# Adding the gate's context in PSUM by a TensorE product in each of eight steps, instead of by a ScalarE copy of a stored tile

**Profile.** How to read it: one execution, slowest core, us unless ns; L and a number is a source line. 1 busy time by engine, 2 the same in 40 slices (tenths; PEclk the granted TensorE clock), 3 DMA queues, 4 the chain that set the end, 5 groups by cost and what they waited for, 6 DMA issues and landing times.

```text
span 327.5 us, 9136 instructions; the slowest of 8 cores (324.1 to 327.5 us)
## 1 busy us (share of the span) xinstructions
PE 294.1 (90%) x3444; PEld 151.6 (46%) x3444; DVE 257.8 (79%) x514; ACT 236.5 (72%) x411; POOL 126.4 (39%) x337
## 2 busy tenths in 40 slices
PE   6998888889889998999999998899999888989983
PEld 2783443434434454455445433333545443355753
DVE  7519998589799788789997999979746888996343
ACT  3782765457889787799879771898887888888731
POOL 4674443565476145523532713113162250012122
PEclk9999999799999999999999999999999999999998
DMA  5053629011002000000460230000000000000000
GB/s 129 0 194 82 203 69 195 5 32 51 3 0 69 2 1 2 3 1 2 147 145 5 68 78 2 1 5 0 3 2 2 6 4 4 3 2 2 3 18 16
DMA packets 16050, 12.77 MB, mean 39 GB/s; under 512 B 3304, under 2 KB 15368, under 8 KB 16008
## 3 DMA queue, kind: packets, MB, share of 16 engines
q1 hardware_dynamic: 15720, 11.99, 13.5%
q10 hardware_dynamic: 288, 0.21, 0.4%
HBM read 6.83 MB, written 5.18 MB: 37 GB/s over the span
## 4 chain that ended last, share of the span: by engine, by line
PE 50%; DVE 22%; ACT 9%; issue 8%; SPq 6%; POOL 3%; DMA 2%; POOLq 0%; ACTq 0%; DVEq 0%
DVE l_negp L1061 12%; PE ps L1244 10%; PE ps L1202 6%; PE ps L1225 5%; PE ps L1754 4%; ACT l_pT L1010 4%; SPq L957 3%; PE ps L1280 3%; PE ps L1775 2%; PE ps L1361 2%; PE ps L1770 2%; PE ps L1371 2%; DVE l_negm L1061 2%; DMA w_sb<-in_w_pack 2%; PE ps L1264 2%
## 5 line engine op out<-in xcount | busy, mean ns | idle before, releaser
L1010 ACT ACTIVATE l_pT<-ps 128x1024 f32<-128x1024 f32 (+1 forms) x144 | 138.5, 975 | 27.8 <-PE ps L1225 21.1
L1061 DVE TENSOR_REDUCE l_negp<-ps 128x2 f32<-128x1024 f32 (+3 forms) x120 | 139.9, 1182 | 16.7 <-PE ps L1202 13.6
L1244 PE MATMUL ps<-l_pT,vs 128*9 128x256 f32 (+1 forms) x1408 | 83.7, 334 | 1.4 <-ACT l_pT L1010 0.6
L1202 PE MATMUL ps<-Ks,Qs 48*128 48x512 bf16 (+3 forms) x368 | 56.2, 328 | 7.0 <-DVE l_negp L1061 1.8
L1225 PE MATMUL ps<-Qs,Ks 51*128 51x256 bf16 (+1 forms) x704 | 53.3, 247 | 2.6 <-DVE l_negp L1061 1.0
L1244 PEld LDWEIGHTS ps<-l_pT,vs 128*9 128x9 f32 x1408 | 26.2, 89 | 27.2 <-issue 19.3
L1225 PEld LDWEIGHTS ps<-Qs,Ks 51*128 51x128 bf16 x704 | 23.3, 94 | 28.8 <-issue 11.8
L1202 PEld LDWEIGHTS ps<-Ks,Qs 48*128 48x128 bf16 x368 | 17.2, 93 | 41.0 <-issue 30.1
L978 POOL CAST l_mparts<-l_negm 128x8 bf16<-128x8 f32 (+1 forms) x36 | 7.0, 195 | 69.3 <-DVE l_negm L1071 60.7
L990 POOL TENSOR_SCALAR_AFFINE_SELECT l_pT<-l_pT 128x512 f32<-128x512 f32 x32 | 20.3, 637 | 28.1 <-ACT l_pT L1010 28.0
L1061 DVE TENSOR_REDUCE l_negm<-ps 128x2 f32<-128x768 f32 (+3 forms) x24 | 23.6, 1040 | 0.4 <-PE ps L1209 0.2
(11 more groups left out here) (180 smaller groups left out, 437.3 us busy)
## 6 DMA issues: line engine op xcount, KB each, us to landing
Ks<-scr_k SPq DMA_DIRECT2D x4, 288.0 KB, 5.6
scr_q<-Ks SPq DMA_DIRECT2D x2, 384.0 KB, 3.2
scr_k<-Ks SPq DMA_DIRECT2D x2, 384.0 KB, 4.1
Ks<-scr_k SPq DMA_DIRECT2D x8, 96.0 KB, 2.3
Qs<-l_mrows SPq DMA_DIRECT2D x48, 3.0 KB
Qs<-scr_q SPq DMA_DIRECT2D x6, 96.0 KB, 2.3
Qs<-scr_q SPq DMA_DIRECT2D x2, 288.0 KB, 4.6
x_tm<-in_x SPq DMA_DIRECT2D x4, 128.0 KB, 4.4
```

The lines of the kernel that those rows point to most:

```text
L1010: act.activation(dst, src, ACT.Exp, scale=SCALE).then_inc(exped, 1)
L1061: dve.tensor_reduce(dst, src, AX_X, ALU.max, negate=True).then_inc(reduced, 1)
L1202: last = pe.matmul(outs[par], Qs[s.layer][r:r + PRODUCT_ROWS, s.g * PAIRS + h2, qs:qs + P], Ks[s.layer][r:r + PRODUCT_ROWS, s.g * PAIRS + ...
L1244: last = pe.matmul(pv_ps[VCOLS * h:VCOLS * h + HD + 1, x.lo:s.nq], vs[s.layer][:, x.kt + i, s.g * GH + h, :], pT[m % PRING][:, h, i * s.nq ...
```

**Starting point.**

| | before |
|---|---|
| time, median of 3 runs (us) | 330.62 (329.64 to 330.77) |
| the profiled execution's own time (us) | 329.27 |
| its span, slowest core (all cores) (us) | 327.5 (324.1 to 327.5) |
| TensorE (PE) busy | 294.1 us, 90% |
| VectorE (DVE) busy | 257.8 us, 79% |
| ScalarE (ACT) busy | 236.5 us, 72% |
| GpSimd (POOL) busy | 126.4 us, 39% |
| chain of waits that ended last | PE 50%, DVE 22%, ACT 9%, issue 8% |

**Computes.**

```python
attn = attn @ out_w + out_b
x = x + attn
ctx = attn.reshape(b * s, d)
xs = _ln(x, g1, b1).reshape(b * s, d)
vs = jnp.zeros_like(xs)
def step(carry, _):
    xs, vs = carry
    u = jnp.tanh(ctx @ w_ctx + xs @ w_x + b_inl)
    vn = vs + DT * (u - xs - vs)
    xn_ = xs + DT * vn
    return ((xn_, vn), None)
(xs, vs), _ = jax.lax.scan(step, (xs, vs), None, length=NUM_ITERS)   # 8
```

**Change tried.** The fill becomes a product of TensorE, with the folded weight and the turned attention output `aT`, in each step of each chunk. The tile `cx`, its copy, the context's product beside `out`, and two semaphores go. `aT` moves to the part of the work tile that `cx` had, as it now has to live through all steps, and no longer shares its place with `n_tm` and `uu`. The scheduler's entries follow, and its bonuses and one constant of its rule for warming matmuls are set anew, so that the order of the other work changes too.

```diff
-MID_STEPS = (["xo", "turn_attn", "xb", "out", "scale1", "ctx", "turn1", ("fill", -1), ("lag", -1)]
+MID_STEPS = (["xo", "turn_attn", "xb", "out", "scale1", "turn1", ("fill", -1), ("lag", -1)]
...
-    ("max", "pe"): 0.197, ("key", "pe"): 0.096, ("weigh", "pe"): -0.081, ("out", "pe"): 0.338,
-    ("turn", "pe"): 0.31, ("turn", "act"): 0.467, ("turn", "sp"): 2.242, ("weigh", "act"): 0.165,
-    ("out", "dve"): 0.398, "mid": (0.347, 0.196, 0.401, 0.47), "last": (0.024, 0.3, 0.607), "first": 1.182,
-    "set": -1.45, ("of", "max"): (0, 0, 0, 0, 0, -0.034, 0, 0, 0),
-    ("of", "key"): (0, 0.096, 0, 0.006, 0, 0, 0, 0, 0)}
-AHEAD = 0.18
+    ("max", "pe"): 0.197, ("key", "pe"): 0.096, ("weigh", "pe"): -0.081, ("out", "pe"): 0.256,
+    ("turn", "pe"): 0.292, ("turn", "act"): 0.467, ("turn", "sp"): 1.751, ("weigh", "act"): 0.165,
+    ("out", "dve"): 0.398, "mid": (0.347, 0.196, 0.401, 0.47), "last": (0.078, 0.274, 0.607), "first": 1.182,
+    "set": -1.563, ("of", "max"): (0, 0, 0, 0, 0, -0.034, 0, 0, 0.002),
+    ("of", "key"): (0, 0.096, 0, 0.006, 0.174, 0, 0.165, 0, -0.067)}
+AHEAD = 0.279
...
-WINDOW_US, WARM_LEVEL, WARM_LEAST, WARM_SPARE, WARM_MOST = 3.41, 4414, 1281, 0.194, 6
+WINDOW_US, WARM_LEVEL, WARM_LEAST, WARM_SPARE, WARM_MOST = 3.41, 4088, 1281, 0.194, 6
...
-            return [("pe", 2 * product_us(w), "full"), added] if kind == "mid" else [("pe", product_us(w), "full")]
+            return [("pe", product_us(w), "full"), added] if kind == "mid" else [("pe", product_us(w), "full")]
...
         if name[0] == "fill":
-            return [("act", act_us(w, 0, True), None)]
+            return [product]
...
-    aT = n_tm = uu = [work[:, b, 0, :] for b in nb]
+    n_tm = uu = [work[:, b, 0, :] for b in nb]
...
-    cx = hT = yT = [work[:, b, 3, :] for b in nb]
+    aT = hT = yT = [work[:, b, 3, :] for b in nb]
...
-        elif name == "ctx":
-
-            act.wait_ge(x1_ready, b + 1)
-            act.activation(cx[b], other_half[b], ACT.Copy).then_inc(cx_ready, 1)
...
-        elif name[0] == "fill":
-            k = name[1]
-            if k < 0:
-                act.wait_ge(cx_ready, b + 1)
-                act.wait_ge(xs_ready, b + 1)
-            else:
-                act.wait_ge(tanhed[b % 2], iters(b, k + 1))
-            act.activation(bank[b], cx[b], ACT.Copy).then_inc(refilled[b % 2], 1)
...
-            tokens_out(pe, bank[b], aT[b], W("o0"))
-            pe.matmul(other_half[b], fold.o_ctx_and_bias_row[:, 0:P], aT[b], start=True, stop=True).then_inc(c_mm, 1)
+            tokens_out(pe, bank[b], aT[b], W("o0")).then_inc(c_mm, 1)
         elif name == "turn1":
-            pe.wait_ge(cx_ready, b + 1)
+            pe.wait_ge(x1_ready, b + 1)
             ln1.wait_scaled(pe, b)
...
-            pe.wait_ge(refilled[b % 2], iters(b, k + 1))
             pe.matmul(bank[b], wx_of[k], ring[b][k % 2], start=False, stop=True, skip_group_check=True)\
                 .then_inc(z_ready[b % 2], 1)
+        elif name[0] == "fill":
+
+            k = name[1]
+            if k < 0:
+                pe.wait_ge(xs_ready, b + 1)
+            else:
+                pe.wait_ge(tanhed[b % 2], iters(b, k + 1))
+            pe.matmul(bank[b], fold.o_ctx_and_bias_row[:, 0:P], aT[b], start=True, stop=True)
```

More of the change, by code:

```diff
@@ L416, in chunk_jobs @@
             return [turn, act2]
-        if name == "ctx":
-            return [act]
         if name == "stats3":
@@ L587, in chunk_needs @@
                 after(first[name])
-                if name == "turn1":
-                    after("ctx")
                 if name == "scale4":
@@ L1531, in middle_stage @@
     ln1, ln2, ln3, ln4 = (RowNorm(ctx, nc, norms, i, chunks) for i in range(1, 5))
-    (at_turned, aT_ready, c_mm, xo_ready, eps3_ready, x1_ready, n1_turned, xs_ready, cx_ready, xs_turned,
+    (at_turned, aT_ready, c_mm, xo_ready, eps3_ready, x1_ready, n1_turned, xs_ready, xs_turned,
      x2_ready, xb_ready, xx_ready, n2_turned, hT_ready, o_mm, x3_ready, y1_turned, y1T_ready, lin_mm, y2_turned,
      y2T_ready, own_yT_ready, own_scaled, v_mm) = (sem(n) for n in (
-         "at_turned aT_ready c_mm xo_ready eps3_ready x1_ready n1_turned xs_ready cx_ready xs_turned "
+         "at_turned aT_ready c_mm xo_ready eps3_ready x1_ready n1_turned xs_ready xs_turned "
          "x2_ready xb_ready xx_ready n2_turned hT_ready o_mm x3_ready y1_turned y1T_ready lin_mm y2_turned "
          "y2T_ready own_yT_ready own_scaled v_mm").split())
-    f_mm, gelued, z_ready, tanhed, refilled, moved, lagged = (
-        [sem(f"{n}{half}") for half in range(2)] for n in "f_mm gelued z_ready tanhed refilled moved lagged".split())
+    f_mm, gelued, z_ready, tanhed, moved, lagged = (
+        [sem(f"{n}{half}") for half in range(2)] for n in "f_mm gelued z_ready tanhed moved lagged".split())
     def ups(b, n):
```

**Predicted.** TensorE was taken as the limit from 90 to 240 us; 17.6 us of products less 9.2 us idle left 8.4 us, less 3.4 us for relief, idle closing elsewhere and order, hence 5 us more: 335.6 us, range 327.5 to 342.0 us.

**Effect.** Slower: a run takes 6.3% more time than it did.

| | before | after |
|---|---|---|
| time, median (us) | 330.66 (329.64 to 330.77) | 351.73 (349.67 the lowest) |
| ratio of the times | | 1.0627, 95% interval 1.0592 to 1.0662 |
| the profiled execution's own time (us) | 329.27 | 350.91 |
| its span, slowest core (all cores) (us) | 327.5 (324.1 to 327.5) | 348.6 (343.9 to 348.6) |
| TensorE busy, idle in the span (us) | 294.1, 33.4 | 308.7, 39.9 |

The kernel is 21.1 us slower by these medians. Idle is the span less the busy time.

A forecast was written before the change was run, and what follows sets the result against it.

The forecast's parts named there:

- TensorE is the fullest engine there and the products cost on balance: Gate's steps woven into the attention, 90 to 240 us: TensorE busy 140.8 of 150 us; at least 8 us left over.
- 17.6 us of new products: Gate's steps on TensorE: 32 fill products less four context products, 28 net at about 0.63 us each.
- TensorE's 9.2 us of idle time: TensorE's time left from 90 to 240 us, part of it waiting that can't be filled.
- 8.4 us as a surplus: Products' time over TensorE's idle time in the gate's stretch; less 3.4 us for gains elsewhere, hence 5 us.
- ScalarE's relief: Fills and context copies leave ScalarE; a tenth of 13.9 us, 1.4 us, gained where the chain of waits runs over it.
- A new order that may win one or two: The instructions' new order, counted as a possible gain of one or two us within the 3.4 us taken off.
- The loop of one chunk gets no shorter: Gate's loop: the fill ran beside VectorE's move before and does so after, so no gain per step.
- TensorE's own time: Claim that the loss is 28 net products of some 0.63 us on a TensorE queue without room, 17.6 us.

**Why the prediction was wrong.**

The main cause of the measured outcome is the order of the instructions. The change gave the fill an entry of its own in TensorE's queue, and the list scheduler laid out all engines anew around it with new constants. With the change's products made in the order of before the kernel took 337.2 us, 7.0 us over before; in its own order it took 350.9 us, 20.3 us over. So 7.0 of the 20.3 us are the fill by TensorE, and 13.3 us are the new order, the place of the fill in it included.

- **TensorE is the fullest engine there and the products cost on balance (right, but the size came out by luck).** The prediction took 17.6 us of new products, filled TensorE's 9.2 us of idle time with them, kept 8.4 us as a surplus, and 7.0 us once ScalarE's relief was taken off. Measured with the order held: 7.0 us for 28 net products. Both terms were too large, though: TensorE's busy time rose by 10.8 us (294.1 to 304.9) and its idle time fell by 3.0 us (33.4 to 30.4). The two errors cancelled. When 32 unused products were added to the kernel before and all else left, they cost 8.4 us, 0.26 us each, where a product was put at 0.63 us.
- **ScalarE's relief is small (forecast 1.4 us, measured too small to see).** The kernel with ScalarE's fills kept and the products added, and the one with the fills gone, differ by 1.4 us; four products more in the first make up 1.0 us of that, which leaves 0.4 us, less than the noise of the two.
- **"A new order that may win one or two" (the step that failed).** The new order lost 13.3 us. It was entered as a small gain, since the diff shows only constants and a changed entry, and what an order is worth can't be read from a trace of the old one. Yet the range took no loss from it at all, and that was the mistake: the order of every engine was about to be made again.
- **"The loop of one chunk gets no shorter" (nearly right, and not where the time went).** From tanh to tanh a step of the last chunk took 1.87 us before and 1.86 us after, one of the third chunk 2.09 and 1.84 us. The third chunk began its steps at 168 us in place of 146 us, and less of the attention was made beside the first two chunks: between 84 and 112 us TensorE made 104 records of its weighted sums before, and after it makes 32. The last chunk ended at 235 us in place of 221 us. With the products in the old order it was 104 records, 150 us and 229 us.
- **Where in the kernel the 13.3 us lie.** On the slowest cores about half are lost by the start of the last tanh (234.9 against 228.5 us with the products in the old order), and half behind it: from there to the end it is 113.7 us, against 106.8 us in the old order and 106.9 us before, with 1466 records of TensorE left to make in place of 1400 in both, 48 of the 66 more being weighted sums.
- **Is it ScalarE, standing 18.0 us before its tanh?** That is no sign of the new order: with the products in the old order it stands 15.2 us. Before it was 1.8 us, with the fills in the gap.
- **Was it TensorE's own time after all?** Not in the main. With the fill's product left out of the kernel after and its order kept, the time was 353.1 us; with the fill given back to ScalarE in that order 357.7 us. Both kernels were granted less clock (0.951 and 0.945 on the slowest core, 0.980 after), which can be up to 10 and 13 us of them by an estimate from clock and span. With that taken off, the products may be worth up to 6.8 us in this order, about what they cost in the old one, and the kernel with ScalarE's fills is still at least 11.3 us over before.
- **Was it that the fill stops TensorE for the tanh?** With each fill's product moved right ahead of its gate product in the new order, the time was 355.0 us, no less than the 350.9 us of after. In the order of before the same separation costs 8.7 us (345.9 against 337.2 us). So with joined products the new order costs 17.8 us and with separate ones 5.0 us; the two effects don't add up, and how much of the 13.3 us is the fill's place stays open.
- **Constants or entries?** The constants alone, in the kernel before, cost 12 us (342.7 us), of which up to 5 us are a lower clock. The entries with the constants of before took 358.0 us, more than the 350.9 us of both. So the entries make the loss and the new constants, costly elsewhere, lessen it here.

That the attention pushed out of the gate's stretch is what in the order costs is argued from the trace, by the counts above, the late third chunk and the longer end; no run put the weighted sums back into the new order. The kernel with the new constants alone keeps 104 records there, begins its third chunk at 152 us, and is slower by 12 us all the same, so an order can lose time in other ways as well, and which share belongs to each stays open.

A smaller part is the clock. On every core, TensorE of the kernel after stands 1.96 to 1.97 us for a scaled tile shortly before the first gate step. The timeline of the slowest core:

```profile
82.34 0.66 PE L1357 MATMUL ps<-ident,m_work 128*128 128x128 f32 x2 [1.97 <-DVE m_work L1346]
```

and the stretch around it, then the next one (columns: busy us and records of TensorE, its weight loads, VectorE, ScalarE and GpSimd, then granted clock, DMA share and GB/s):

```profile
80.00:84.00 4.00, 2.03 (x13) 1.00 (x9) 2.49 (x4) 1.41 (x3) 2.12 (x4) 0.72 0.00 0
84.00:88.00 4.00, 4.00 (x13) 3.46 (x14) 2.24 (x4) 0.75 (x2) 0.00 (x0) 0.50 0.00 0
```

A granted clock of 0.50 is the lower level, 1.2 GHz. The mean of most cores is about 0.989 after and 0.996 before; 0.7% of 346 us is 2.4 us of full clock, an estimate of the most that it can have added there. On the slowest cores it is 0.980 and 0.991, by the same reckoning 3.8 us.

**What to carry to other kernels.**

Where a program orders its own instructions, a change of one operation's engine is two changes: measure it first in the old order, with the new operation put where its consumer stands, and only then let the order be made again. Busy time that an engine has left tells how much work fits, not whether the order will put it there; count the other work that shares the stretch before and after. An engine that becomes idle for longer while it gets more work points at the order, not at the work. And where work is left out to learn its price, compare the granted clock first: here the kernel without the product had lost some 3% of its clock, and its time alone would have said that the product is free.

**What the runs showed of the hardware.**

A product's own duration said little of its price. TensorE was busy for 90% of the span of before, two products in a row took 1.31 us, and yet added products cost 0.25 to 0.26 us each at the end: 32 unused ones in the kernel before 8.4 us, and the change's 28 net ones in the old order 7.0 us. With the latter, TensorE's busy time rose by 10.8 us and its idle time fell by 3 us. The Trainium skill, page "Perfetto Trace Analysis", section "Identifying the Most-Contended Engine", says that matmul busy share is not a good measure of how close TensorE is to its peak; these two runs agree, as a share of 90% did not show what more work would cost.

Taking matmuls away lowered TensorE's clock. The kernel after without the fill's product has a granted clock of 0.72 between 220 and 250 us on its slowest core, with TensorE busy for 26.08 of 30 us in 171 records; with the product it is 1.00, at 27.30 us and 210 records.

The unused product added to the kernel before, begun with `start=True` in the other half of the gate's PSUM bank, cost the gate its context term: what ScalarE had copied into the first half was overwritten by the gate product (`start=False`), not added to. The output departs from the reference by a relative 0.04486, to all digits the same as in the kernel after without its context product. The Trainium skill, page "PSUM — Partial Sum Buffer", section "The four PSUM rules", states that a group's starting matmul clears the written bits of its whole bank on the quadrants that it touches, and that a later matmul without it then overwrites; this run agrees.
